# Convolution in blocks of sixteen features of one channel group, with neighbours' rows gathered into one operand, and another order of the second layer's pieces

### What is the reference?

```python
def _L1_cond_ref(x, c, weight, c_weight, bias):        # C=32, K=9, 4 groups, pad 4
    out = lax.conv_general_dilated(x, weight, window_strides=(1,), padding=[(4, 4)],
                                   dimension_numbers=('NCH', 'OIH', 'NCH'), feature_group_count=4)
    return out + jnp.einsum('nd,od->no', c, c_weight)[:, :, None] + bias[None, :, None]

def _L1_ffn_ref(x, gate, kernel, bias, lora_A, lora_B, lora_A_shared, lora_B_shared):
    base_out = jnp.matmul(x, kernel) + bias
    A_eff, B_eff = jnp.einsum('bn,nri->bri', gate, lora_A), jnp.einsum('bn,nor->bor', gate, lora_B)
    Ax, Ax_s = jnp.einsum('bri,bti->btr', A_eff, x), jnp.einsum('ri,bti->btr', lora_A_shared, x)
    delta = jnp.einsum('bor,btr->bto', B_eff, Ax) + jnp.einsum('or,btr->bto', lora_B_shared, Ax_s)
    return base_out + delta

x = x + _L0_ffn_ref(_L0_cond_ref(x, ...), ...)
x = x + _L1_ffn_ref(_L1_cond_ref(x, ...), ...)
```

### What was edited?

A tile of the convolution is now one channel group (8 channels) by sixteen features, of all 16 sequences of a block. Its main operand takes three products; what comes from the blocks of features on either side (four features each, high and low parts) is copied into the four quarters of a second operand `around`, which takes two. So a tile has five matmuls instead of nine. ACT makes the four copies; the bias add goes from ACT (four instructions) to DVE (one). The weights grow from 384 to 1024 columns and are split in four steps. The context product moves from the start to step 32. The convolution and all behind it come one step later (`CONV_AT`, `CTX_AT`, `BACK_AT`, `AX_AT`, `LIN_AT`), so there is one more step. `lora_b` and the shared rows get buffers of their own, the second half of `lora_b` goes from step UNITS to UNITS + 2, and the kernel's four splits go to steps UNITS to UNITS + 3. `turned` and `cin` get one buffer more. The host's layouts follow.

```diff
-KERNEL_AT = (UNITS - 8, UNITS - 7, UNITS + 1, UNITS + 2)
+LORA_B2_AT = UNITS + 2
+KERNEL_AT = UNITS
 TURN_AT = UNITS - 5
 SPLIT_AT = TURN_AT + 1
-CONV_AT = TURN_AT + 2
-CTX_AT = TURN_AT + 3
-BACK_AT = TURN_AT + 4
-SHARED_AT = UNITS + 2
-AX_AT = UNITS + 3
-LIN_AT = UNITS + 4
+CONV_AT = TURN_AT + 3
+CTX_AT = TURN_AT + 4
+BACK_AT = TURN_AT + 5
+SHARED_AT = UNITS + 1
+AX_AT = UNITS + 4
+LIN_AT = UNITS + 5
...
             def convolve(q):
                 t = claim("conv", q)
...
-                for j in range(3):
-                    for w, x in ((0, 0), (0, 1), (1, 0)):
-                        last = pe.matmul(t, convw[:, w, j * P:(j + 1) * P], cin[:, q % 2, x, :, j:j + P],
-                                         start=(n == 0), stop=(n == 8))
+                for n, (w, x) in enumerate(THREE):
+                    pe.matmul(t, convw[:, w, g * P:(g + 1) * P], main_rows(q, x), start=(n == 0), stop=False)
+                pe.wait_ge(around_hi, q + 1)
+                pe.wait_ge(around_lo, q + 1)
+                for w in range(2):
+                    last = pe.matmul(t, convw[:, w, (NG + g) * P:(NG + g + 1) * P], by_batch(around[:, q % 3, :]),
+                                     start=False, stop=(w == 1))
...
+                act.activation(main_rows(q, 0), places(turned[q % 2]), ACT.Copy).then_inc(turn_hi, 1)
+                act.wait_ge(turn_hi, q + 1)
+                act.activation(around[0:32, q % 3, 0:FLAT - 1], cin[0:32, q % 3, 0, 2:FLAT + 1], ACT.Copy)
+                act.activation(around[96:128, q % 3, 0:FLAT - 1], cin[96:128, q % 3, 0, 0:FLAT - 1],
+                               ACT.Copy).then_inc(around_hi, 1)
+            def around_low(q):
+                act.wait_ge(turn_lo, q + 1)
+                act.activation(around[32:64, q % 3, 0:FLAT - 1], cin[0:32, q % 3, 1, 2:FLAT + 1], ACT.Copy)
+                act.activation(around[64:96, q % 3, 0:FLAT - 1], cin[96:128, q % 3, 1, 0:FLAT - 1],
+                               ACT.Copy).then_inc(around_lo, 1)
...
-                for b in range(QB):
-                    n = q * QB + b
-                    last = act.activation(couts[q % 2][:, b * P:(b + 1) * P], bank("conv", q)[:, b * P:(b + 1) * P],
-                                          ACT.Identity, bias=ctxb[:, n:n + 1])
...
+                dve.tensor_tensor(places(couts[q % 2]), places(bank("conv", q)),
+                                  ctxb[:, g, tb * BB:(tb + 1) * BB].unsqueeze(2).to_broadcast([P, BB, S]),
+                                  ALU.add).then_inc(freed["conv"], 1)
...
             def second_layer_last(v):
-                if v == LORA_B_AT + 1:
-                    lora_b_hi(1)
+                if v == LORA_B_AT:
+                    lora_b_hi(0)
+                if at_step(v, BACK_AT, NQ):
+                    back_in_hi(v - BACK_AT)
                 if at_step(v, SPLIT_AT, NQ):
                     turned_hi(v - SPLIT_AT)
-                if v in KERNEL_AT:
-                    kernel_hi(KERNEL_AT.index(v))
+                if at_step(v, KERNEL_AT, PH):
+                    kernel_hi(v - KERNEL_AT)
...
-                if at_step(v, BACK_AT, NQ):
-                    back_in_hi(v - BACK_AT)
```

More of the change, by code:

```diff
@@ L39 @@
 CONVW_AT = 2 * IT
+CTX_MM_AT = 2 * IT + 4
 LORA_A_AT, LORA_B_AT = UNITS - 8, UNITS
-KERNEL_AT = (UNITS - 8, UNITS - 7, UNITS + 1, UNITS + 2)
+LORA_B2_AT = UNITS + 2
+KERNEL_AT = UNITS
 TURN_AT = UNITS - 5
 SPLIT_AT = TURN_AT + 1
-CONV_AT = TURN_AT + 2
-CTX_AT = TURN_AT + 3
-BACK_AT = TURN_AT + 4
-SHARED_AT = UNITS + 2
-AX_AT = UNITS + 3
-LIN_AT = UNITS + 4
+CONV_AT = TURN_AT + 3
[4 more added lines that the diff above has]
+LIN_AT = UNITS + 5
 STEPS = LIN_AT + TB * H // P + 1
 FIRST = 128 + B + 1
-START = dict(w0=128, emb=B, b0=1, w1=128, b1=1, w2=KX, b2=KX, cw=128, fside=1, sel=128, own=B // 4, one=B)
-CONV_W = 3 * P
+START = dict(w0=128, emb=B, b0=1, w1=128, b1=1, w2=KX, b2=KX, sel=128, own=B // 4, one=B)
+CTX = dict(emb=B, cw=4 * P, fside=4)
+NG = S // 8
+CONV_W = 2 * NG * P
+STRIDE = S + 1
+FLAT = BB * STRIDE
 KEEP = dict(ident=128, delta=32, wmix=32 * KX, gate=4 * GB, gate_a=GB, delta_a=R // 4, sgu=IT * 2 * G, sd=C * IT, bias=C, bk=32, quarter=4)
@@ L68 @@
 KEEP_AT, KEEP_W = spans(KEEP)
+CTX_AT_, CTX_W = spans(CTX)
 def second_layer(v):
@@ L75, in second_layer @@
         out.append((("lora_a", v - LORA_A_AT), "dve2"))
-    if v == LORA_B_AT:
+    if v == CTX_MM_AT:
+        out.append((("ctx",), "dve2"))
+    if v == LORA_B2_AT:
         out.append((("lora_b", 1), "dve2"))
     if 0 <= v - LIN_AT < TB * C:
-        out.append((("lin", *divmod(v - LIN_AT, C)), "dve2"))
+        out.append((("lin", *divmod(v - LIN_AT, C)), "lin"))
     if v >= AX_AT and (v - AX_AT) % C == 0 and (v - AX_AT) // C < TB:
-        out.append((("ax", (v - AX_AT) // C), "dve2"))
+        out.append((("ax", (v - AX_AT) // C), "ax"))
     if 0 <= v - CONV_AT < NQ:
-        out.append((("conv", v - CONV_AT), "act2"))
+        out.append((("conv", v - CONV_AT), "conv"))
     return out
@@ L130, in ring_order, with ffn_block_kernel @@
     return out
-def ffn_block_kernel(nc, start, keep, conv, codes, zeros, x_rows, x_phase, k_raw, lora_a, lora_b, shared, out):
+def ffn_block_kernel(nc, start, keep, conv, codes, zeros, x_rows, x_phase, k_raw, lora_a, lora_b, shared, ctx_raw, out):
     ring = ring_order()
     place = {tile: n for n, (tile, _) in enumerate(ring)}
-    turns = {"act": 0, "dve": 0, "act2": 0, "dve2": 0, "att": 0}
+    turns = {"act": 0, "dve": 0, "dve2": 0, "att": 0, "conv": 0, "ax": 0, "lin": 0}
     freed_at = []
@@ L162, in ffn_block_kernel @@
         abr = sb("abr", [P, TOK], F32R)
-        convw = sb("convw", [P, 2, 3 * P], F32R)
+        convw = sb("convw", [P, 2, CONV_W], F32R)
+        lb_f = sb("lb_f", [P, 4, H])
+        shb = sb("shb", [P, H])
         kc = sb("kc", [P, KEEP_W])
@@ L188, in first, with ctx_part @@
             return acc_f[0:rows, a:b]
-        conv_f = load[:, 512:512 + CONV_W]
+        conv_f = load[:, 0:CONV_W]
+        ctx_f = load[:, CONV_W:CONV_W + CTX_W]
+        def ctx_part(name):
+            a, b = CTX_AT_[name]
+            return ctx_f[:, a:b]
         att_own = acc_f[0:B, 1088:1088 + (B // 4) * KX].rearrange("b (n k) -> b n k", k=KX)
@@ L213, in k_f, with by_batch, main_rows, places @@
         def k_f(k):
[L214 removed]
+            return load[:, 2048 + 512 * k:2560 + 512 * k]
         la_f = load[:, 2048:4096].rearrange("p (k n) -> p k n", k=4)
[L216 to L217 removed]
+        shb_f = shb[64:96, :]
         sha_f = att_rows[:, :, :].rearrange("p n k -> p (n k)").rearrange("p (k r) -> p k r", k=PH)
         ar = wgu[:, 0:3072].rearrange("p (h k t r) -> p h k t r", h=2, k=PH, t=TB)
[L222 to L223 removed]
+        cin = wgu[:, 3072:3072 + 6 * (FLAT + 2)].rearrange("p (s x e) -> p s x e", s=3, x=2)
+        around = wgu[:, 6252:6252 + 3 * FLAT].rearrange("p (s e) -> p s e", s=3)
+        kr = wgu[:, 7836:11932].rearrange("p (h k c m) -> p h k c m", h=2, k=PH, c=C)
         br = wd[0:96, 2048:6144].rearrange("p (t h c m) -> p h t c m", h=2, t=TB, c=C)
[L225 to L227 removed]
+        turned = (load[:, 4096:4608], load[:, 4608:5120])
+        couts = (load[:, 0:512], load[:, 512:1024])
+        backs = (load[:, 1024:1536], load[:, 1536:2048])
+        def by_batch(flat):
+            return flat.rearrange("p (b e) -> p b e", b=BB)[:, :, 0:S]
+        def main_rows(q, x):
+            return by_batch(cin[:, q % 3, x, 1:1 + FLAT])
+        def places(tile):
+            return tile.rearrange("p (b m) -> p b m", b=BB)
         gsel_two = (agg[:, :, :].rearrange("p (k b) r -> p k (b r)", k=2),
@@ L246, in ffn_block_kernel @@
         resid_in = [sem(f"resid_in{t}") for t in range(TB)]
-        k_in, la_in, lb_in, shared_in = sem("k_in"), sem("la_in"), sem("lb_in"), sem("shared_in")
-        k_rest_in = [sem(f"k_in{k}") for k in range(1, PH)]
+        la_in, lb_in, shared_in = sem("la_in"), sem("lb_in"), sem("shared_in")
+        k_rest_in = [sem(f"k_in{k}") for k in range(PH)]
         stored = [sem(f"stored{i}") for i in range(3)]
         filled = sem("filled")
-        freed = {name: sem(f"freed_{name}") for name in ("act", "dve", "act2", "dve2", "att")}
+        freed = {name: sem(f"freed_{name}") for name in ("act", "dve", "dve2", "att", "conv", "ax", "lin")}
         memsets = sem("memsets")
@@ L269, in ffn_block_kernel @@
         pads = sem("pads")
+        ctx_in = sem("ctx_in")
+        around_hi, around_lo = sem("around_hi"), sem("around_lo")
         ax_pads = sem("ax_pads")
@@ L363, in _ @@
             sp.dma_start(la_f, lora_a).then_inc(la_in, 16)
[L364 to L367, removed]
+            sp.dma_start(lb_f[:, :, :], lora_b).then_inc(lb_in, 16)
+            sp.dma_start(shb_f, shared[64:96, 0:H]).then_inc(shared_in, 16)
             sp.wait_ge(agg_ready, TB)
@@ L370, in _ @@
             is_filled(sp, "lora_a", PH - 1)
[L371 to L374, removed]
+            for k in range(PH):
```

(117 more changed lines are left out.)

53 lines of the change are left out of this document (26 added, 27 removed).

### Where does the old version spend its time?

One profiled execution on the slowest core, in us unless ns is written; L12 is line 12 of the kernel. 1 busy time (PEld: TensorE's weight loads), 2 busy tenths in 40 slices (PEclk: granted clock), 3 DMA queues, 4 the chain that ended last, 5 costly groups with the idle time before them and its releaser, 6 DMA issues.

```text
span 483.7 us, 6752 instructions
## 1 busy us (share of the span) xinstructions
PE 463.0 (96%) x2037; PEld 372.3 (77%) x2037; DVE 390.6 (81%) x598; ACT 284.3 (59%) x529; POOL 337.7 (70%) x276
## 2 busy tenths in 40 slices
PE   5999999999999999999999999999999769999997
PEld 3878788878887888887788888788785548787875
DVE  3699999989999799999988999989986555544431
ACT  5476686656657766566766666575573664343310
POOL 2549989869999878999978899989887532111000
PEclk9999999999999999999999999999999889999999
DMA  8473544250000002000001300001000001111112
GB/s 320 149 239 115 212 132 141 121 191 1 1 1 1 1 1 89 0 1 1 0 3 47 112 0 1 1 1 51 37 2 0 27 1 45 43 45 44 45 43 87
DMA packets 11316, 28.45 MB, mean 59 GB/s; under 512 B 1264, under 2 KB 1776, under 8 KB 10000
## 3 DMA queue, kind: packets, MB, share of 16 engines
q1 hardware_dynamic: 11136, 27.76, 16.1%
q10 hardware_dynamic: 144, 0.26, 0.1%
HBM read 23.82 MB, written 4.19 MB: 58 GB/s over the span
## 4 chain that ended last, share of the span: by engine, by line
PE 77%; POOL 9%; issue 9%; ACT 2%; DVE 1%; DMA 1%; ACTq 0%; POOLq 0%
PE psum L428 32%; PE psum L440 16%; PE psum L501 8%; PE psum L452 7%; POOL acc L804 4%; PE psum L413 3%; PE psum L489 3%; PE psum L509 2%; POOL resid L822 2%; PE psum L401 2%; POOL hid L810 2%; PE psum L474 1%; PE psum L417 1%; PE psum L398 1%; ACT acc L583 1%
## 5 line engine op out<-in xcount | busy, mean ns | idle before, releaser
L428 PE MATMUL psum<-mixed,wgu 128*128 128x512 f32 x896 | 245.2, 391 | 0.1
L912 DVE SCALAR_TENSOR_TENSOR acc<-psum,kc,acc 128x512 f32<-128x512 f32 x336 | 235.2, 746 | 9.1 <-PE psum L428 8.5
L428 PEld LDWEIGHTS psum<-mixed,wgu 128*128 128x128 f32 x896 | 167.3, 188 | 37.2 <-DVE wgu L966 0.9
L822 POOL TENSOR_TENSOR resid<-resid,part 128x512 f32<-128x512 f32 x112 | 145.1, 1295 | 8.9 <-ACT part L603 6.1
L440 PE MATMUL psum<-hid,wd 128*128 128x512 f32 x448 | 139.4, 394 | 6.4 <-DVE wd L974 3.2
L591 ACT ACTIVATE acc<-psum,kc 128x512 f32<-128x512 f32 x112 | 76.3, 685 | 68.9 <-PE psum L428 55.9
L440 PEld LDWEIGHTS psum<-hid,wd 128*128 128x128 f32 x448 | 83.3, 188 | 28.2 <-DVE acc L912 5.2
L804 POOL TENSOR_TENSOR acc<-acc 128x512 f32<-128x512 f32 x56 | 74.3, 1326 | 38.3 <-ACT acc L583 36.8
L923 DVE SCALAR_TENSOR_TENSOR resid<-psum,kc,resid 128x512 f32<-128x512 f32 x112 | 83.3, 745 | 3.8 <-PE psum L440 3.7
L603 ACT ACTIVATE part<-psum,kc 128x512 f32<-128x512 f32 x112 | 76.4, 682 | 4.3 <-PE psum L440 4.3
L810 POOL TENSOR_TENSOR hid<-acc,hid 128x512 fp32r<-128x512 f32 x56 | 72.5, 1296 | 0.7 <-ACT hid L596 0.7
(11 more groups left out here) (103 smaller groups left out, 327.2 us busy)
## 6 DMA issues: line engine op xcount, KB each, us to landing
load<-codes SPq DMA_DIRECT2D x22, 256.0 KB, 3.1
resid<-codes SPq DMA_DIRECT2D x20, 256.0 KB, 3.7
load<-x_rows SPq DMA_DIRECT2D x4, 1024.0 KB, 6.4
resid<-x_phase SPq DMA_DIRECT2D x4, 1024.0 KB, 5.0
out<-part SPq DMA_DIRECT2D x16, 256.0 KB, 2.0
load<-lora_a SPq DMA_DIRECT2D x1, 1024.0 KB, 4.6
load<-k_raw SPq DMA_DIRECT2D x4, 256.0 KB, 5.6
load<-lora_b SPq DMA_DIRECT2D x1, 1024.0 KB, 4.8
```

Source lines behind the costliest of these rows:

```text
L428: last = pe.matmul(t, wgu_v[:, it, kind, g, :], mixed_v[:, tb % 2, half, g, :], start=(half == 0), stop=(half == 1))
L822: pool.tensor_tensor(r, r, part[:, n % 3, :].rearrange("p (b o) -> p b o", b=BB), ALU.add).then_inc(added, 1)
L912: dve.scalar_tensor_tensor(a, bank(name, u, g), sgu[:, u % IT, kind, g:g + 1], a, ALU.mult, ALU.add).then_inc(freed["dve"], 1)
```

### What were the times without the change?

| what | value |
|---|---|
| median of three runs | 485.89 us (485.8 to 486.44) |
| the profiled execution, its own time | 485.5 us |
| its span in the trace | 483.7 us |
| PE busy | 463.0 us (96%), 2037 matmuls |
| DVE busy | 390.6 us (81%) |
| ACT busy | 284.3 us (59%) |
| POOL busy | 337.7 us (70%) |
| chain that ended last | PE 77%, POOL 9%, issue 9% |

### What happened to the run time?

The kernel now needs 0.76% less time.

The changed kernel takes 482.30 us (median of four runs, 481.28 to 482.87) against 485.85 us for the kernel before (485.44 to 486.44): a ratio of 0.9924, 95% interval 0.9903 to 0.9944, so 3.6 us faster. The forecast was 476.5 us, 9.4 us faster. The time lies inside the forecast's range, but the gain is 3.6 us where 9.4 had been forecast.

A forecast was written before the change was run, and what follows sets the result against it. PE was taken to bound the kernel from the first LoRA-down product to the end; 40 x 0.234 = 9.4 us saved there, the other terms about even, gave 476.5 us, between 470 and 483.

The forecast's parts named there:

- PE bounds the kernel from the first LoRA-down product to its end: From that product to the end, PE's chain of matmuls was to set the time, before and after the change.
- saves four matmuls in each of ten convolutions there: From the first LoRA-down product on: 40 matmuls fewer at 0.234 us, 9.4 us off the path.
- the stretch ahead of the first LoRA-down product comes out about even: Between the FFN's last steps and that product: extra step and copies lengthen, moved `lora_b` half, spread splits, earlier loads shorten.
- a step of PE in the late stretch: Late stretch: ACT, gaining about 0.9 us, at some 4.2 us of PE's step of about 5.3 us.
- reliefs without a size: Ahead of the first LoRA-down product: `lora_b` half in PE's idle time, kernel splits spread out, earlier loads; no us given.
- The extra step: Ahead of the first LoRA-down product: with the copies it lengthens the stretch, taken as about evened out; no size alone.
- its strongest rival: ACT's in-order copies hold up the pipeline; extra step and FFN's last steps cost some 12 us: 488.5 us, slower 0.10.
- the larger weight split costs perhaps 1 us: In the FFN, on DVE: the larger weight split was to cost perhaps 1 us.
- the FFN's last steps give back: In the FFN's last steps: fewer pieces were to give back about the weight split's cost, perhaps 1 us.
- The clock: Ahead of the first LoRA-down product: granted clock cited at 0.83, with no us of its own.

### Why the forecast had the direction and not the size

**What happened.** The kernel got 3.6 us faster. PE's shorter convolutions gave 6.4 us in the stretch from the second tile of the linear layer to the last (73.86 to 67.46 us), and the FFN's last steps gave 1.7 us. Two costs took most of that back. The FFN's stretch with the weight split on DVE became 2.5 us longer (39.79 to 42.29 us). ACT's gather copies made the stretch between the FFN's end and the second linear tile, where the second layer's pipeline fills, 2.4 us longer (33.35 to 35.79 us). With the copies of 13 of the 16 tiles and three of the four subtractions of the weight split left out, the kernel took 476.97 us, 5.3 us less than as changed.

**That PE bounds the kernel from the first LoRA-down product to its end, and saves four matmuls in each of ten convolutions there: right, but the sum was too large.** Ten convolutions do stand there before and after. Nine matmuls took 2.10 to 2.13 us and five take 1.18 us, so a convolution gives 0.94 us; 4 x 0.234 = 0.94 us had been forecast. The stretch became 6.9 us shorter (92.69 to 85.76 us) and not 9.4. The first product itself took 0.9 us longer and the convolution behind it 1.49 instead of 1.18 us, the clock's loss behind PE's longer standing (below). One wait of PE for ACT and DVE in the second block of tokens took about 0.45 us (one gap between linear tiles shrank by 0.45 instead of 0.90 us); without most of the copies the stretch from the second linear tile to the last took 67.04 instead of 67.46 us. The remaining 0.8 us lie for the most part in the sixteen tiles of the linear layer, each 0.04 to 0.07 us longer (2.79 us for twelve matmuls late in the kernel, against 2.73 before); the cause of that stays open.

**That the stretch ahead of the first LoRA-down product comes out about even: wrong, and this is the step that failed.** From the FFN's end to that product the kernel took 24.39 us instead of 21.34, 3.05 us more. The forecast had the row that mattered, ACT busy 8.21 of 10 us there, and had estimated the gather copies at 0.59 us each. It summed the copies against a step of PE in the late stretch only, and set reliefs without a size against them where ACT was already the fullest engine. The copies took 0.64 us each, 2.56 us a tile, and the four bias instructions that left ACT had taken 1.14 us. From 379 to 407 us ACT's busy time rose from 15.8 to 26.5 of 28 us. With the copies left out from the fourth tile on, the stretch from the FFN's end to the second linear tile fell from 35.79 to 33.07 us and the kernel took 479.31 us. The fall was only 2.7 us for 15.4 us of copies: then DVE was the next to be full, with 22.1 of 25 us. It had taken over the bias add, and its subtractions wait for POOL. What the bias add alone costs there was not isolated.

**The extra step, which the forecast and its strongest rival both priced as a cost: taking it out gave nothing.** With the convolution and the linear layer one step earlier again, the first LoRA-down product came 7.3 us sooner, and the second linear tile no sooner (36.15 against 35.79 us), because the linear layer's weights, split by ACT and then POOL, were not ready; the kernel took 483.29 us. Moving 1.2 us of ACT's and 1.4 us of DVE's work to behind that product brought it 2.8 us forward and the kernel nothing (482.14 us). In both, the chain to PE's next wait runs through ACT's list, some 20 us long. That list has to be done before PE can run freely, wherever its pieces stand.

**That the larger weight split costs perhaps 1 us, which the FFN's last steps give back: both were mis-sized.** The stretch with the split cost 2.5 us and the last steps gave 1.7. Four pieces of 256 columns took DVE 0.41, 1.44, 1.14 and 1.14 us, since three of them waited for a POOL instruction to end; the FFN has little room for it on DVE, which was busy 39.35 of 40 us from 180 to 220 us in the kernel before as well. In one piece of 1024 columns the same work took 1.21 us, and the kernel 480.35 us.

**The clock** came back as a small loss. In the trace after, the granted clock was 0.50 from 391 to 401 us, behind 7.25 us in which PE stood, and the twelve matmuls of the first LoRA-down product took 5.40 us there, against 2.77 us for a later one: the lower level, 1.2 GHz, for nearly all of them. Before they took 4.51 us behind 3.88 us of standing. PE does not stand again between that product and the second linear tile, so these 0.9 us lie on the path; they are part of the 2.4 us of the stretch up to that tile and aren't added to it.

What wasn't isolated: the 1.7 us that the FFN's last steps gave. They fit the one convolution fewer, the four matmuls fewer in the others, and the DVE instructions that moved out of them, but no run took these alone.

### What carries over to other kernels?

Work taken from the bounding engine and given to another is free only where the other has room: sum the receiver's list in each stretch of the pipeline, above all where it fills, and not in the steady steps alone. Where an engine's in-order list is the bound, moving its pieces about moves a wait and no time; ask at a later mark, not at the first one that comes earlier. Cutting an elementwise instruction into pieces multiplies its chances to wait for another engine, so on DVE beside a busy POOL one long subtraction of SBUF operands was cheaper than four short ones.

### What did the runs show of the hardware?

DVE's subtractions with both operands in SBUF and POOL's elementwise instructions hardly ran together. A 128x256 subtraction took 0.41 us where it started first and 1.14 to 1.44 us where POOL had; it then ended 0.27 or 0.28 us after POOL's instruction, less than the 0.41 us that it took alone. A 128x512 POOL product took 2.32 instead of 1.29 us behind a 128x1024 subtraction. DVE instructions with an operand in PSUM kept their time beside POOL (0.743 us after, 0.746 before).

An ACT copy of 32 partitions by 527 elements took 0.64 us, and one of 128 by 512 took 0.62 us: four copies of a quarter of the partitions cost four times one copy of all.
